# Transposes between the first modulation columns, ScalarE modulation in two-tile pieces, and later columns for the second modulation, in an eight-core adaLN transformer block

## The chip, the cores and the metric

The kernel runs on the eight cores of one Trainium2 chip. Each core computes 128 of the 1024 rows of the output; no core sends anything to another. The metric is the device time of the slowest core, in microseconds (us).

## What is computed

One transformer block with adaptive layer norm, all in fp32. A vector `c` of 256 numbers gives six modulation vectors of 256 each:

```python
mod = (_silu(L0_c) @ L0_wmod).reshape(L0_c.shape[0], 6, 1, -1)
sa, ca, ga, sb, cb, gb = (mod[:, 0], mod[:, 1], mod[:, 2], mod[:, 3], mod[:, 4], mod[:, 5])
ga = (2 * (ga >= 0) - 1) * jnp.maximum(jnp.abs(ga), 0.25)
gb = (2 * (gb >= 0) - 1) * jnp.maximum(jnp.abs(gb), 0.25)
h = _layernorm(x, axis=-1) * (1 + ca) + sa
x = x + ga * _L0_attn_ref(h, L0_attn_Wqkv, L0_attn_bqkv, L0_attn_Wout, L0_attn_bout)
h = _layernorm(x, axis=-1) * (1 + cb) + sb
x = x + gb * _L0_ffn_ref(h, ...)
```

`x` has 1024 rows of 256. Attention has 16 query heads of 16 and 4 key and value groups. The feed-forward part is a mixture of 8 experts of inner width 256, of which each row keeps the top two.

## The kernel before, in words

Every core gets `x` rolled so that its own 128 rows are tile 0, computes keys and values of all eight tiles of 128 rows, and queries for tile 0 alone. Five engines have an order written out by hand each, and semaphores are the only link between them. Every engine carries out its list strictly in order, so an instruction that waits holds all that stand behind it.

The places that the change touches, in the order of time:

- **Loads.** SyncE issues `first_sb`, two pairs of tiles of `x`, `w_mod_a` (512 KB, the weights of `sa` and `ca`), the other two pairs, `w_qkv`, the bias rows, small ones, `w_mod_b` (the other four modulation vectors), `w_out`, and the expert weights in four pairs. The second of these pairs waits for all transposes (`xT_full`), the third for `q_full` and `kv_full`.
- **Warm-up and first modulation.** TensorE runs 30 dummy products (`keep_warm`, L832, 128 columns, two records each in fp32) until `w_mod_a` is there. Then come four *columns* (L826): `sa` and `ca` as columns in PSUM bank 7, each of two one-column products, four records, with one dummy product between them. The last frees VectorE, which copies `shift_a` (L614) and makes `scale_a` = 1 + column (L615).
- **Normalised tiles.** VectorE takes statistics of each pair of tiles (L564, L569, L571), GpSimd the power -1/2 (L326), and VectorE normalises even tiles (L575), ScalarE odd ones (L411). The result is `xn`, which the profile calls `early`.
- **Transposes and modulation.** `transpose_half` (L860) transposes four tiles, two chunks of 128 columns each, into two PSUM banks. ScalarE modulates chunk 0 of the half (L418) and VectorE chunk 1 (L595), 128x512 each, at the same time. `project_half` (L870) then makes keys and values of the four tiles, after four more dummy products. Half 1 follows in the same way; the query product (L894) stands between its transposes and its projection.
- **Keys and queries as high and low parts.** `key_high` (L425), `query_high` (L432), `key_low`, `q_low`, their transposes (L880, L885) and copies out of PSUM (`query_operand` L438, `key_operand` L442).
- **Second modulation.** Two columns of `sb` stand on TensorE after the third group of these transposes (`mod_b_column(2, c)`, bank 2), and VectorE copies them (L664). Two columns of `cb` stand in `mod_b_scales`, the first entry of the table `BETWEEN`, between the second and the third product of exponent scores. VectorE makes `scale_b` of them (L720).
- **Maxima and scores.** `half_scores` (L927) makes scores of a query tile against half the keys, VectorE takes their maximum (L669) through three PSUM banks; `unit_scores` (L959) makes the scores again with the maximum taken off, and ScalarE takes the exponential (L475). The table `BETWEEN` says which other steps follow each `unit_scores`.

After that come the attention values, the output projection, the router and the experts; the change doesn't touch them.

Of the kernel before, what the change touches and what calls it, by code (L numbers as in the profile page):

```python
# [10 lines left out]
ALU = mybir.AluOpType  # L11
ACT = mybir.ActivationFunctionType
# [65 lines left out]
def adaln_block(nc, first, x, wmod_a, wmod_b, wqkv, rows, wout, rwt, bgu, bdown, wgu, wdown, out):  # L78

    with ExitStack() as ctx:  # L80
# [40 lines left out]
        def w_down(e):  # L121
# [88 lines left out]
        tanh_c, silu_step, silu_ready, mod_a_full, mod_a_ready, mod_b_full, mod_b_ready = map(  # L210
            sem, ("tanh_c", "silu_step", "silu_ready", "mod_a_full", "mod_a_ready", "mod_b_full", "mod_b_ready"))
# [189 lines left out]
        def _(act):  # L401
# [44 lines left out]
            modulate(0)  # L446
# [3 lines left out]
            modulate(1)  # L450
# [110 lines left out]
        def _(dve):  # L561
# [30 lines left out]
            def modulate(half):  # L592
                dve.wait_ge(mod_a_ready, 2)
                dve.wait_ge(xT_full, half + 1)
                nc.vector.tensor_scalar(hT[:, 1, half * BLK:(half + 1) * BLK], ps[:, 2 * half + 1, :], scale_a[:, 1:2],  # L595
                                        shift_a[:, 1:2], ALU.mult, ALU.add).then_inc(hT_dve, 1)
# [51 lines left out]
            modulate(1)  # L648
# [14 lines left out]
            dve.wait_ge(mod_b_full, 1)  # L663
            nc.vector.tensor_copy(shift_b[:, :], ps[:, 2, 0:C]).then_inc(mod_b_ready, 1)  # L664
# [45 lines left out]
            for n in range(H):  # L710
                if n >= HALF_FIRST:
                    half_max(n, 0)
                half_max(n, 1)
                if n == HPG // 2 - 1:
                    split_shift(1, 0, 0)
                if n % HPG == HPG - 1:
                    split_shift(n // HPG + 2, n // HPG, 1)
                if n == HPG - 1:
                    dve.wait_ge(misc_full, misc_count(("scale",)))
                    nc.vector.tensor_scalar(scale_b[:, :], ps[:, 7, 0:C], 1.0, None, ALU.add).then_inc(misc_free, 1)  # L720
                if n == 3 * HPG + 1:
                    normalise_heads(0)
# [99 lines left out]
        def _(pe):  # L822
# [10 lines left out]

            pe.wait_ge(warm_ready, 1)
# [11 lines left out]
            def mod_b_column(bank, i):  # L846

                pe.wait_ge(mod_b_in, 16)
                return columns(ps[:, bank, i % C:i % C + 1], w_mod_b, D + i * P)

            def transpose_half(half):

                for t in range(half * HALF, (half + 1) * HALF):
                    if t % 2 == 0:
                        pe.wait_ge(xn_dve, t // 2 + 1)
                    else:
                        pe.wait_ge(xn_act, t // 2 + 1)
                    for c in range(C):
                        at = (t % HALF) * P
                        last = nc.tensor.transpose(ps[:, 2 * half + c, at:at + P], xn[:, t, c * P:(c + 1) * P], ident)  # L860
                last.then_inc(xT_full, 1)

            def project_half(half):

                pe.wait_ge(hT_act, half + 1)
                pe.wait_ge(hT_dve, half + 1)
                for t in range(half * HALF, (half + 1) * HALF):
# [20 lines left out]
            transpose_half(0)  # L888
# [3 lines left out]
            transpose_half(1)  # L892
# [16 lines left out]
            for c in range(C):  # L909
                last = mod_b_column(2, c)  # L910
            last.then_inc(mod_b_full, 1)

            def half_scores(n, half):
# [10 lines left out]
                if at == 2:  # L924

                    pe.wait_ge(mod_b_ready, 1)
# [76 lines left out]
            def mod_b_scales():  # L1003
                misc_free_before(("scale",))
                for c in range(C):
                    last = mod_b_column(7, C + c)
                last.then_inc(misc_full, 1)

            def gate_chunk(b, c):

                pe.wait_ge(q_ready, G)
# [183 lines left out]
```

## Time and profile before

| | |
|---|---|
| time, median of 3 runs | 95.8 us (95.67 to 96.03) |
| the profiled execution's own time | 95.71 us |
| its span on the slowest core, 3 | 93.9 us (the others 92.5 to 93.7) |
| TensorE busy | 86.4 us, 92% of the span |
| VectorE, ScalarE, GpSimd busy | 58.5, 48.0, 42.8 us |
| chain that ended last | TensorE 69%, DMA 9%, ScalarE 9%, VectorE 7% |

The span runs from the first to the last instruction of the core; the time of the execution is 1.8 us more. In the rows, PE is TensorE's product and PEld its weight load, which overlaps the product before it; DVE is VectorE, ACT is ScalarE, SPq the queue of SyncE that issues transfers. A group of instructions is named by its line, what it writes and what it reads. In brackets stands how long the engine sat idle before it, and what ended that.

### The profile page before, as it was taken

How to read it: one execution, taken by the hardware profiler on the slowest of the kernel's cores; microseconds unless marked ns; L12 is line 12 of the kernel's file. 1: busy time of each engine (PE TensorE's matmuls, PEld its weight loads, DVE VectorE, ACT ScalarE, POOL GpSimd, SP SyncE). 2: the span in 40 equal slices, each digit the busy share in tenths (PEclk: the TensorE clock that was granted, in tenths of full speed). 3: DMA queues.
4: the chain of work that ended last, by engine and by line, in shares of the span. 5: the costliest groups of instructions: out<-in, count | busy, mean ns of one | idle time of the engine just before them, and what ended most of it. 6: DMA issues, size and time to landing. Idle time of an engine off the chain costs nothing.

```text
span 93.9 us, 1639 instructions; the slowest of 8 cores (92.5 to 93.9 us)
## 1 busy us (share of the span) xinstructions
PE 86.4 (92%) x537; PEld 67.1 (71%) x537; DVE 58.5 (62%) x167; ACT 48.0 (51%) x108; POOL 42.8 (46%) x46
## 2 busy tenths in 40 slices
PE   5999499999989999999999999999999999999960
PEld 5999498979968986446745437267998787788840
DVE  0560787597898899799768370843485793347120
ACT  5000223584686899897559778420232634436310
POOL 7931321200099979999998898393200000000000
PEclk9999999999999999999999999999999999999997
DMA  2699998988999202992000000000000000000001
GB/s 52 116 80 232 372 204 255 383 331 328 349 311 293 105 3 59 415 311 108 0 7 0 0 0 0 0 3 7 0 0 0 0 0 0 0 3 0 0 0 56
DMA packets 2648, 10.29 MB, mean 110 GB/s; under 512 B 440, under 2 KB 704, under 8 KB 1744
## 3 DMA queue, kind: packets, MB, share of 16 engines
q1 hardware_dynamic: 2640, 10.19, 35.4%
q8 instruction: 4, 0.07, 0.3%
q14 instruction: 4, 0.03, 0.1%
HBM read 10.06 MB, written 0.13 MB: 109 GB/s over the span
## 4 chain that ended last, share of the span: by engine, by line
PE 69%; DMA 9%; ACT 9%; DVE 7%; issue 2%; SPq 1%; DVEq 0%
DMA w_mod_a<-in_wmod_a 9%; PE ps L973 8%; PE ps L959 8%; PE ps L1119 7%; PE ps L832 5%; PE ps L927 4%; PE ps L870 4%; PE ps L981 4%; PE ps L1096 4%; PE ps L1101 4%; PE ps L1097 4%; DVE neg_half L669 4%; ACT probs L475 4%; PE ps L826 3%; PE ps L1065 2%
## 5 line engine op out<-in xcount | busy, mean ns | idle before, releaser
L669 DVE TENSOR_REDUCE neg_half<-ps 128x1 f32<-128x512 f32 x32 | 20.4, 684 | 2.9 <-PE ps L927 2.7
L475 ACT ACTIVATE probs<-ps 128x512 f32<-128x512 f32 (+1 forms) x40 | 18.7, 526 | 4.5 <-PE ps L959 4.5
L832 PE MATMUL ps<-warm 128*128 128x128 f32 x108 | 15.6, 299 | 1.0 <-DVE warm L599 1.0
L832 PEld LDWEIGHTS ps<-warm 128*128 128x128 f32 x108 | 14.4, 211 | 1.1 <-DVE warm L599 1.0
L959 PE MATMUL ps<-queries,keys 128*128 128x512 f32 (+1 forms) x40 | 14.1, 411 | 0.4 <-ACT probs L475 0.4
L959 PEld LDWEIGHTS ps<-queries,keys 128*128 128x128 f32 x40 | 7.1, 188 | 7.6 <-ACT probs L475 4.2
L368 POOL TENSOR_TENSOR queries<-early,gu_high 128x512 fp32r<-128x512 f32 x8 | 10.8, 1374 | 2.7 <-DVE gu_high L691 2.7
L927 PE MATMUL ps<-keys,queries 128*128 128x512 f32 x32 | 11.5, 422 | 0.0
L326 POOL TENSOR_TENSOR rstd<-var_eps,minus_half 128x2 f32<-128x2 f32 (+1 forms) x5 | 3.7, 735 | 10.8 <-DVE var_eps L571 10.8
L973 PE MATMUL ps<-probs,v_op 128*32 128x512 f32 x64 | 8.3, 603 | 0.0
L411 ACT ACTIVATE early<-x_sb,minus_mean,rstd 128x256 f32<-128x256 f32 x4 | 2.4, 600 | 9.1 <-DVE minus_mean L588 9.1
L539 ACT COPY probs<-ps 128x256 f32<-128x256 f32 x8 | 3.0, 372 | 7.8 <-PE ps L1110 7.7
L792 DVE SCALAR_TENSOR_TENSOR probs<-probs,ps 128x256 f32<-128x256 f32 x8 | 3.3, 417 | 5.4 <-ACT probs L532 5.4
L1096 PE MATMUL ps<-gu_high,keys 128*128 128x512 f32 x16 | 6.4, 400 | 0.0
L927 PEld LDWEIGHTS ps<-keys,queries 128*128 128x128 f32 x32 | 5.8, 188 | 0.8 <-issue 0.2
L691 DVE CAST gu_high<-early 128x512 fp32r<-128x512 f32 x8 | 5.6, 747 | 0.0
L368 POOL TENSOR_TENSOR gu_low_own<-gu_first,gu_high 128x512 fp32r<-128x512 f32 x4 | 5.1, 1283 | 0.7 <-ACT gu_high L489 0.6
L981 PEld LDWEIGHTS ps<-first_sb,attn_raw 128*128 128x128 f32 x32 | 3.9, 191 | 1.6 <-ACT queries L466 0.9
L1101 PE MATMUL ps<-gu_high,keys 128*128 128x512 f32 x16 | 5.0, 394 | 0.0
L564 DVE BATCH_NORM_STATS2 stats<-x_sb 128x6 f32<-128x256 f32 x8 | 3.0, 416 | 3.2 <-DMA x_sb<-in_x 3.2
L336 POOL TENSOR_SCALAR b_gu_raw<-b_gu_raw 40x256 f32<-40x256 f32 x1 | 0.9, 854 | 8.8 <-PE ps L927 8.8
L527 ACT ACTIVATE probs<-ps 128x256 f32<-128x256 f32 x8 | 3.1, 388 | 3.0 <-PE ps L1101 3.0
(141 smaller groups left out, 168.2 us busy)
## 6 DMA issues: line engine op xcount, KB each, us to landing
early<-in_wgu SPq DMA_DIRECT2D x3, 1024.0 KB, 6.8
x_sb<-in_x SPq DMA_DIRECT2D x4, 256.0 KB, 8.3
w_mod_b<-in_wmod_b SPq DMA_DIRECT2D x1, 1024.0 KB, 10.4
gu_first<-in_wgu SPq DMA_DIRECT2D x1, 1024.0 KB, 12.6
w_mod_b<-in_wdown SPq DMA_DIRECT2D x1, 1024.0 KB, 6.4
gu_first<-in_wdown SPq DMA_DIRECT2D x1, 1024.0 KB, 7.8
w_mod_a<-in_wmod_a SPq DMA_DIRECT2D x1, 512.0 KB, 8.6
w_qkv<-in_wqkv SPq DMA_DIRECT2D x1, 384.0 KB, 8.6
```

What stands on the lines that cost most here:

```text
L368: nc.gpsimd.tensor_tensor(gu_low[e][:, c, :], w_gu[e // 2][:, e % 2, c, :], gu_high[:, e, c, :].bitcast(F32), ALU.subtract).then_inc(gu_lo, 1)
L475: nc.scalar.activation(probs[:, quad % PROB_BUFS, kt % 4, cols], ps[:, MAX_BANKS + n % SCORE_BANKS, cols], ACT.Exp, scale=1.0 / HD).then_i ...
L669: nc.vector.tensor_reduce(neg_half[:, n, half:half + 1], ps[:, at % MAX_BANKS, :], AXIS_X, ALU.max, negate=True).then_inc(max_done, 1)
L691: nc.vector.tensor_copy(gu_high[:, e, c, :], w_gu[e // 2][:, e % 2, c, :]).then_inc(gu_hi_dve, 1)
L832: nc.tensor.matmul(ps[:, bank, 0:P], warm[:, :], warm[:, :], start=True, stop=True)
L927: nc.tensor.matmul(ps[:, at % MAX_BANKS, :], q_max[:, g, i, :], k_op[:, g // 2, half * BLK:(half + 1) * BLK], start=True, stop=True).then_ ...
L959: nc.tensor.matmul(ps[:, MAX_BANKS + n % SCORE_BANKS, cols], k_op[:, u // 2, kt * P:(kt + 1) * P], q_exp[:, u, heads, :].rearrange("p i t ...
L973: last = nc.tensor.matmul(ps[j * VW:(j + 1) * VW, 6, :], v_op[:, 4 * part + j, u, :], probs[:, quad % PROB_BUFS, j, :], start=(part == 0), ...
L981: last = nc.tensor.matmul(ps[:, 7, i * VW:i * VW + SUMS], attn_raw[:, u % 2, i * P:(i + 1) * P], add_parts, start=True, stop=True)
L1096: nc.tensor.matmul(ps[:, bank, :], h2_high[:, c, :], gu_high[:, e, c, :], start=False, stop=False)
L1101: last = nc.tensor.matmul(ps[:, bank, :], h2_low[:, c, :], gu_high[:, e, c, :], start=False, stop=(c == C - 1))
L1119: last = nc.tensor.matmul(ps[:, 0, 0:D], actT[:, e % 2, c, :], w_down(e)[:, c, :], start=False, stop=(e == EXPERTS - 1 and c == IC - 1))
```

## The change

Four edits, all in the hand-written order of three engines:

1. TensorE: the single dummy products between the four columns, and two behind them, go. Behind each column stand the two transposes of one tile (`transpose_tile`). Four dummy products still stand ahead of the first projection.
2. The copy of `shift_a` and the making of `scale_a` move from VectorE to ScalarE (as a bias of ones, from the tile `warm`).
3. ScalarE modulates both chunks of half 0, in pieces of two tiles (128x256); VectorE modulates nothing there. In half 1 both engines keep their chunk, in two pieces each. The projection waits for each pair of tiles by itself.
4. The `sb` columns move from ahead of the first `half_scores` to `mod_b_scales`, in bank 7, so that four columns stand there. VectorE's copy of `shift_b` moves to just ahead of `scale_b`.

```diff
@@ ScalarE
-            def modulate(half):
+            def modulation_columns():
+                act.wait_ge(mod_a_full, 1)
+                act.wait_ge(warm_ready, 1)
+                nc.scalar.copy(shift_a[:, :], ps[:, 7, 0:C]).then_inc(mod_a_ready, 1)
+                nc.scalar.activation(scale_a[:, :], ps[:, 7, C:2 * C], ACT.Identity, bias=warm[:, 0:1]).then_inc(mod_a_ready, 1)
+
+            def modulate(tp, chunks):
+
                 act.wait_ge(mod_a_ready, 2)
-                act.wait_ge(xT_full, half + 1)
-                nc.scalar.activation(hT[:, 0, half * BLK:(half + 1) * BLK], ps[:, 2 * half, :], ACT.Identity,
-                                     scale=scale_a[:, 0:1], bias=shift_a[:, 0:1]).then_inc(hT_act, 1)
+                act.wait_ge(xT_full, tp // 2 + 1)
+                at = (tp % 2) * 2 * P
+                for c in chunks:
+                    nc.scalar.activation(hT[:, c, tp * 2 * P:(tp + 1) * 2 * P], ps[:, 2 * (tp // 2) + c, at:at + 2 * P],
+                                         ACT.Identity, scale=scale_a[:, c:c + 1], bias=shift_a[:, c:c + 1]).then_inc(hT_act, 1)
...
             normalise(1)
-            modulate(0)
+            modulation_columns()
+            modulate(0, (0, 1))
+            modulate(1, (0, 1))
             normalise(2)
             normalise(3)
             key_high(0)
-            modulate(1)
+            modulate(2, (0,))
+            modulate(3, (0,))
@@ VectorE
             pair_variances(2)
-            dve.wait_ge(mod_a_full, 1)
-            nc.vector.tensor_copy(shift_a[:, :], ps[:, 7, 0:C]).then_inc(mod_a_ready, 1)
-            nc.vector.tensor_scalar(scale_a[:, :], ps[:, 7, C:2 * C], 1.0, None, ALU.add).then_inc(mod_a_ready, 1)
             pair_stats(3)
-            modulate(0)
             pair_variances(3)
...
             value_blocks(0)
-            modulate(1)
+            modulate(2)
+            modulate(3)
...
             value_blocks(1)
-            dve.wait_ge(mod_b_full, 1)
-            nc.vector.tensor_copy(shift_b[:, :], ps[:, 2, 0:C]).then_inc(mod_b_ready, 1)
...
                     dve.wait_ge(misc_full, misc_count(("scale",)))
-                    nc.vector.tensor_scalar(scale_b[:, :], ps[:, 7, 0:C], 1.0, None, ALU.add).then_inc(misc_free, 1)
+                    nc.vector.tensor_copy(shift_b[:, :], ps[:, 7, 0:C]).then_inc(mod_b_ready, 1)
+                    nc.vector.tensor_scalar(scale_b[:, :], ps[:, 7, C:2 * C], 1.0, None, ALU.add).then_inc(misc_free, 1)
@@ TensorE
             for i in range(2 * C):
                 last = columns(ps[:, 7, i:i + 1], w_mod_a, i * P)
-                if i < 2 * C - 1:
-                    keep_warm(5, 1)
-            last.then_inc(mod_a_full, 1)
-            keep_warm(5, 2)
+                if i == 2 * C - 1:
+                    last.then_inc(mod_a_full, 1)
+                last = transpose_tile(i)
+            last.then_inc(xT_full, 1)
...
             def project_half(half):
 
-                pe.wait_ge(hT_act, half + 1)
-                pe.wait_ge(hT_dve, half + 1)
                 for t in range(half * HALF, (half + 1) * HALF):
+                    if half == 0:
+                        pe.wait_ge(hT_act, C * (t // 2 + 1))
+                    else:
+                        pe.wait_ge(hT_act, C * (HALF // 2) + t // 2 - 1)
+                        pe.wait_ge(hT_dve, t // 2 - 1)
...
-            for c in range(C):
-                last = mod_b_column(2, c)
-            last.then_inc(mod_b_full, 1)
...
-                if at == 2:
-
-                    pe.wait_ge(mod_b_ready, 1)
...
             def mod_b_scales():
                 misc_free_before(("scale",))
-                for c in range(C):
-                    last = mod_b_column(7, C + c)
+                for i in range(2 * C):
+                    last = mod_b_column(i)
                 last.then_inc(misc_full, 1)
```

TensorE's list where `w_mod_a` has come in, before. `x2` counts instructions that stand in a row; the columns are the rows with `silu_rep,w_mod_a`, the transposes those with `first_sb,early`, the projection that with `w_qkv,early`.

```order
L832 MATMUL ps<-warm 128x128 x30
L826 MATMUL ps<-silu_rep,w_mod_a 128x1 x2
L832 MATMUL ps<-warm 128x128
...
L832 MATMUL ps<-warm 128x128 x2
L860 MATMUL ps<-first_sb,early 128x128 x8
L832 MATMUL ps<-warm 128x128 x4
L870 MATMUL ps<-w_qkv,early 128x128 x8
```

The same place after the change:

```order
L841 MATMUL ps<-warm 128x128 x30
L835 MATMUL ps<-silu_rep,w_mod_a 128x1 x2
L850 MATMUL ps<-first_sb,early 128x128 x2
...
L841 MATMUL ps<-warm 128x128 x4
L880 MATMUL ps<-w_qkv,early 128x128 x8
L850 MATMUL ps<-first_sb,early 128x128 x8
```

In both, column and filler alternate four times. The filler was one dummy product and is now one tile's two transposes, and the block of eight transposes behind the last column is gone.

ScalarE's list from the first normalised tiles to the queries, before:

```order
L411 ACTIVATE early<-x_sb,minus_mean,rstd 128x256 x2
L418 ACTIVATE early<-ps,shift_a,scale_a 128x512
L411 ACTIVATE early<-x_sb,minus_mean,rstd 128x256 x2
L425 CAST early<-k_f 128x16x2x16
L418 ACTIVATE early<-ps,shift_a,scale_a 128x512
L432 CAST qx<-q_f 128x4x32 x4
```

And after:

```order
L411 ACTIVATE early<-x_sb,minus_mean,rstd 128x256 x2
L418 COPY shift_a<-ps 128x2
L419 ACTIVATE scale_a<-ps,warm 128x2
L427 ACTIVATE early<-ps,shift_a,scale_a 128x256 x4
L411 ACTIVATE early<-x_sb,minus_mean,rstd 128x256 x2
L434 CAST early<-k_f 128x16x2x16
L427 ACTIVATE early<-ps,shift_a,scale_a 128x256 x2
L441 CAST qx<-q_f 128x4x32 x4
```

Six instructions stand where one stood ahead of the third normalised tile, and two where one stood ahead of the queries.

TensorE's list from the last key transposes ahead of the maxima to the third product of exponent scores, before (`w_mod_b` columns in two places):

```order
L880 MATMUL ps<-first_sb,early 128x128 x4
L826 MATMUL ps<-silu_rep,w_mod_b 128x1 x4
L927 MATMUL ps<-keys,queries 128x512
...
L959 MATMUL ps<-queries,keys 128x256 x2
L826 MATMUL ps<-silu_rep,w_mod_b 128x1 x4
L959 MATMUL ps<-queries,keys 128x256
L927 MATMUL ps<-keys,queries 128x512 x2
```

And after:

```order
L890 MATMUL ps<-first_sb,early 128x128 x4
L931 MATMUL ps<-keys,queries 128x512
...
L963 MATMUL ps<-queries,keys 128x256 x2
L835 MATMUL ps<-silu_rep,w_mod_b 128x1 x8
L963 MATMUL ps<-queries,keys 128x256
L931 MATMUL ps<-keys,queries 128x512 x2
```

The four products left the place ahead of the first half scores and stand with the other four, eight in a row.

## Rows read from the trace of the kernel before

**Rows 1.** The slowest core, us of span and mean granted clock

```profile
core 3: 93.9 us, clock 0.995
```

**Rows 2.** Chain that ended last, 2 to 22 us: start, us, what

```profile
2.08 8.61 DMA w_mod_a<-in_wmod_a
...
13.07 0.34 PE ps L826 x4
...
13.96 0.89 PE ps L860 x8
...
14.95 0.82 DVE early L595
...
15.91 2.04 PE ps L870 x16
...
19.05 0.78 ACT early L418
...
19.87 2.05 PE ps L870 x16
```

**Rows 3.** Timeline, columns to second projection: start, us, engine, line, out<-in

```profile
11.23 0.30 PEld L832 LDWEIGHTS ps<-warm 128*128 128x128 f32 x2
...
11.90 0.30 PEld L832 LDWEIGHTS ps<-warm 128*128 128x128 f32 x2
11.91 0.60 ACT L411 ACTIVATE early<-x_sb,minus_mean,rstd 128x256 f32<-128x256 f32 x1 [0.46 <-DVE minus_mean L588]
...
13.45 0.16 DVE L614 COPY shift_a<-ps 128x2 f32<-128x2 f32 x1 [0.18 <-PE ps L826]
...
19.87 2.05 PE L870 MATMUL ps<-w_qkv,early 128*128 128x128 f32 x16 [0.20 <-ACT early L418]
```

**Rows 4.** Groups of ScalarE instructions by form: busy us, mean ns

```profile
L418 ACT ACTIVATE early<-ps,shift_a,scale_a 128x512 f32<-128x512 f32 x2 | 1.5, 774 | 2.4 <-PE ps L860 2.4
L517 ACT ACTIVATE attn_raw<-ps,shift_b,scale_b 128x128 f32<-128x128 f32 x1 | 0.5, 457 | 1.7 <-PE ps L1073 1.7
L532 ACT ACTIVATE probs<-ps,half_score 128x256 f32<-128x256 f32 x8 | 3.7, 474 | 0.0
L542 ACT ACTIVATE exp_lg<-lg,minus_top 128x8 f32<-128x8 f32 x1 | 0.3, 301 | 1.0 <-DVE minus_top L765 1.0
L411 ACT ACTIVATE early<-x_sb,minus_mean,rstd 128x256 f32<-128x256 f32 x4 | 2.4, 600 | 9.1 <-DVE minus_mean L588 9.1
```

**Rows 5.** Timeline, two ScalarE instructions back to back

```profile
72.76 0.83 ACT L532 ACTIVATE probs<-ps,half_score 128x256 f32<-128x256 f32 x2
```

**Rows 6.** Timeline, from the last transposes to the first half scores

```profile
22.95 0.58 ACT L438 CAST queries<-ps 128x512 fp32r<-128x512 f32 x1
...
23.89 0.49 PE L927 MATMUL ps<-keys,queries 128*128 128x512 f32 x1
...
24.41 3.39 DVE L669 TENSOR_REDUCE neg_half<-ps 128x1 f32<-128x512 f32 x5 [0.19 <-PE ps L927]
```

**Rows 7.** Timeline, weight loads around the scale columns

```profile
29.74 0.98 PEld L826 LDWEIGHTS ps<-silu_rep,w_mod_b 128*128 128x128 f32 x8
30.64 0.19 PEld L959 LDWEIGHTS ps<-queries,keys 128*128 128x128 f32 x1
```

**Rows 8.** Busy time by stretch: window, us, PE, PEld, DVE, ACT, POOL, granted clock, DMA

```profile
13.40:14.90 1.50, 1.50 (x16) 1.50 (x16) 0.89 (x4) 0.00 (x0) 0.64 (x1) 1.00 0.72 183
28.40:32.20 3.80, 3.80 (x24) 3.43 (x25) 3.16 (x10) 2.79 (x7) 3.64 (x4) 1.00 0.66 226
32.20:36.60 4.40, 4.20 (x23) 3.27 (x22) 4.25 (x10) 4.40 (x13) 3.75 (x4) 1.00 0.01 2
92.00:94.00 2.00, 0.00 (x0) 0.00 (x0) 0.00 (x0) 0.00 (x0) 0.00 (x0) 0.74 0.18 66
```

**Rows 9.** Transfers by line: KB each, median us from issue to landing

```profile
w_qkv<-in_wqkv SPq DMA_DIRECT2D x1, 384.0 KB, 8.6
```

**Rows 10.** Timeline, the issue of `w_qkv`

```profile
5.28 1.18 SPq L274 DMA_DIRECT2D w_qkv<-in_wqkv  x1
```

More of the change, by code:

```diff
@@ L208, in adaln_block @@
             sem, ("warm_ready", "q_zero", "k_ones", "v_ones", "half_ready", "bgu_zero", "pick_ready"))
-        tanh_c, silu_step, silu_ready, mod_a_full, mod_a_ready, mod_b_full, mod_b_ready = map(
-            sem, ("tanh_c", "silu_step", "silu_ready", "mod_a_full", "mod_a_ready", "mod_b_full", "mod_b_ready"))
+        tanh_c, silu_step, silu_ready, mod_a_full, mod_a_ready, mod_b_ready = map(
+            sem, ("tanh_c", "silu_step", "silu_ready", "mod_a_full", "mod_a_ready", "mod_b_ready"))
         gates_full, gates_evac, gate_step, gates_ready, wout_gated, x_biased_ready = map(
@@ L590, in normalise_pair, with modulate @@
                 normalise(2 * tp, x_sb[:, 2 * tp, :], xn[:, 2 * tp, :])
-            def modulate(half):
+            def modulate(tp):
                 dve.wait_ge(mod_a_ready, 2)
-                dve.wait_ge(xT_full, half + 1)
-                nc.vector.tensor_scalar(hT[:, 1, half * BLK:(half + 1) * BLK], ps[:, 2 * half + 1, :], scale_a[:, 1:2],
+                dve.wait_ge(xT_full, HALVES)
+                at = (tp % 2) * 2 * P
+                nc.vector.tensor_scalar(hT[:, 1, tp * 2 * P:(tp + 1) * 2 * P], ps[:, 3, at:at + 2 * P], scale_a[:, 1:2],
                                         shift_a[:, 1:2], ALU.mult, ALU.add).then_inc(hT_dve, 1)
@@ L832, in keep_warm, with transpose_tile @@
                     nc.tensor.matmul(ps[:, bank, 0:P], warm[:, :], warm[:, :], start=True, stop=True)
+            def transpose_tile(t):
+                if t % 2 == 0:
+                    pe.wait_ge(xn_dve, t // 2 + 1)
+                else:
+                    pe.wait_ge(xn_act, t // 2 + 1)
+                for c in range(C):
+                    at = (t % HALF) * P
+                    last = nc.tensor.transpose(ps[:, 2 * (t // HALF) + c, at:at + P], xn[:, t, c * P:(c + 1) * P], ident)
+                return last
             pe.wait_ge(warm_ready, 1)
@@ L840, in _, with mod_b_column, project_half @@
                 last = columns(ps[:, 7, i:i + 1], w_mod_a, i * P)
-                if i < 2 * C - 1:
-                    keep_warm(5, 1)
-            last.then_inc(mod_a_full, 1)
-            keep_warm(5, 2)
-            def mod_b_column(bank, i):
+                if i == 2 * C - 1:
+                    last.then_inc(mod_a_full, 1)
+                last = transpose_tile(i)
+            last.then_inc(xT_full, 1)
+            def mod_b_column(i):
                 pe.wait_ge(mod_b_in, 16)
-                return columns(ps[:, bank, i % C:i % C + 1], w_mod_b, D + i * P)
-            def transpose_half(half):
+                return columns(ps[:, 7, i:i + 1], w_mod_b, D + i * P)
+            def project_half(half):
                 for t in range(half * HALF, (half + 1) * HALF):
-                    if t % 2 == 0:
-                        pe.wait_ge(xn_dve, t // 2 + 1)
-                    else:
-                        pe.wait_ge(xn_act, t // 2 + 1)
-                    for c in range(C):
[L859 to L863, printed above, removed]
-                pe.wait_ge(hT_act, half + 1)
-                pe.wait_ge(hT_dve, half + 1)
-                for t in range(half * HALF, (half + 1) * HALF):
+                    if half == 0:
+                        pe.wait_ge(hT_act, C * (t // 2 + 1))
+                    else:
+                        pe.wait_ge(hT_act, C * (HALF // 2) + t // 2 - 1)
+                        pe.wait_ge(hT_dve, t // 2 - 1)
                     at = (t % HALF) * 2 * KV
@@ L891, in _ @@
             project_half(0)
-            transpose_half(1)
+            for t in range(HALF, KT):
+                last = transpose_tile(t)
+            last.then_inc(xT_full, 1)
             for c in range(C):
@@ L1004, in mod_b_scales @@
                 misc_free_before(("scale",))
-                for c in range(C):
-                    last = mod_b_column(7, C + c)
+                for i in range(2 * C):
+                    last = mod_b_column(i)
                 last.then_inc(misc_full, 1)
             def gate_chunk(b, c):
+                pe.wait_ge(mod_b_in, 16)
                 pe.wait_ge(q_ready, G)
```

1 line of the change is left out of this document (removed).

## The prediction

> **What bounds the kernel now.** I read the cores first. Core 3 is the slowest with 93.9 us at a mean clock of 0.995 [rows 1], so its trace is the one to argue from. Then the chain that ended last [rows 2]. It begins with a transfer: `w_mod_a` lands at 2.08 + 8.61 = 10.69. From there on it is one string of dependent steps. The four columns end at 13.07 + 0.34 = 13.41; the eight transposes at 13.96 + 0.89 = 14.85; the modulation runs from 14.95 to 15.77; the first projection from 15.91 to 17.95. After that come the keys' addition and their high part (1.10 us from 17.95 to 19.05), ScalarE's second modulation from 19.05 to 19.83, and the second projection from 19.87 to 21.92. Third, the timeline at the start of the maxima [rows 6]: `half_scores` starts at 23.89, and VectorE's five maxima follow at 24.41 without a gap. Fourth, the busy time by stretch [rows 8]: from 28.40 to 32.20 TensorE is busy 3.80 of 3.80 us, and from 32.20 to 36.60 ScalarE 4.40 of 4.40. So TensorE bounds the first of these two and ScalarE the second. What lies behind has nothing new in it; a shift at 36.6 should arrive at the end.
>
> All sums are shifts against this execution, whose own time is 95.71 us; the median of the runs shown is 0.09 us above it. A measurement of this kernel can tell about 0.5% from no change, which is 0.48 us here: faster is below 95.32, slower is above 96.28.
>
> **Step A: up to the first projection.** In the stretch of the columns TensorE is paced by weight loads. From one dummy product's loads to the next one's it is 11.90 - 11.23 = 0.67 us for six loads [rows 3], that is 0.112 us each. A dummy product has two loads and so do the two transposes of a tile; the eight transposes took 0.89, or 0.111 each [rows 2]. So filler replaces filler at the same price, and the last column still ends at 13.41. The transposes are then over at 13.41 + 0.22 = 13.63 instead of 14.85. Must they wait for their tiles? The last of these tiles is finished by ScalarE at 11.91 + 0.60 = 12.51 [rows 3], and it is wanted at 13.41. No.
>
> Now ScalarE decides. VectorE's copy started 0.04 after the columns [rows 3]; I give ScalarE the same, 13.45. No row has a two-column ScalarE instruction out of PSUM. The nearest is one of 8 columns with a bias from a tile, 0.301 us [rows 4]. I take 0.07 from the copy's start to the next one's start and 0.30 for that one, so that both are done at 13.82; the ends of the bound are 0.2 and 0.6 us for the two together, the latter if nothing overlaps. The pieces are 128x256 with scale and bias from tiles. 128x512 took 0.774 and 128x128 took 0.457 [rows 4], which is 0.083 per hundred columns, so a piece takes 0.56. Two of ScalarE's 0.474 instructions ran in 0.83 [rows 5], so the second overlaps the first by 0.12, and pieces stand 0.44 apart. Starting at 13.85, the four end at 14.41, 14.85, 15.29 and 15.73. ScalarE released the second projection in 0.04 to 0.05 [rows 2]. The first projection starts at 14.90 instead of 15.91. Its second half wants the other pieces at 14.90 + 1.02 = 15.92 and they are there at 15.78. **A = -1.01.**
>
> Of the pieces the Trainium skill (ScalarE: Activation LUTs, What ACT_TABLE_LOAD costs) says that an instruction takes 186 ns plus 0.833 ns a column, each pointer operand adds about 93 ns, and neighbours overlap by about 93 ns. By that an estimate of a piece is 0.585 us and the spacing 0.49, the projection would start 0.07 later, and the forecast would be 0.07 higher; the rows decide.
>
> The weights of the projection must be there: `w_qkv` is issued at 5.28 [rows 10] and takes 8.6 us [rows 9], landing at 13.9, ahead of 14.90.
>
> **Step B: up to the second projection.** Ahead of the second projection TensorE was idle for 0.20 us, released by ScalarE [rows 3]. Its own work (transposes, query product) was therefore done at 19.67 and will be at 18.66. ScalarE's second modulation starts 1.10 after the first projection's end, at 16.94 + 1.10 = 18.04, and a 0.56 piece releases the projection at 18.65, since the projection no longer waits for all 512 columns. The other piece is there by 19.1 and is wanted at 19.7. **B = -0.20**, so the second projection starts at 18.66, 1.21 earlier. The normalised tiles of pairs 2 and 3 are no bound: VectorE loses the column copies and 0.8 us of modulation ahead of them.
>
> **Step C: `sb` columns taken away.** Ahead of the first half scores TensorE spent about 0.9 us on eight loads (price in step D), but the half scores also need ScalarE's copy of the queries, which ends at 22.95 + 0.58 = 23.53 [rows 6]. With 0.05 for the release they could start at 23.58 instead of 23.89. VectorE's first maximum, and the string behind it, move by the same. **C = -0.31.** The bounds are nothing and -0.9.
>
> **Step D: the same columns added later.** In `mod_b_scales` the eight loads of two columns stand from 29.74 to the next load at 30.64 [rows 7], 0.90 us. Eight more cost another 0.90, and there TensorE is busy all the time [rows 8] and the third product of scores, hence ScalarE's exponential, stands behind. VectorE waits for the same columns; its one extra copy, 0.16 at most like that of `shift_a` [rows 3], ends while TensorE makes the next half scores. I take the whole price. **D = +0.90.** The bounds are 0 (ScalarE hides it) and 0.90.
>
> GpSimd and the transfers: the expert weights' second pair is issued with `xT_full`, about 1.1 us earlier, and later pairs likewise; nobody waits for them in the chain.
>
> **Sum:** -1.01 - 0.20 - 0.31 + 0.90 = -0.62, so 95.71 - 0.62 = 95.09. I put down **95.1**; its own range is 94.8 to 95.4.
>
> **The rivals.**
>
> *ScalarE's pieces don't overlap.* Columns 0.2 + 0.3, pieces 0.60 each, the longest of this width [rows 4]: start 13.98, first pair released at 15.23 (-0.68), second pair at 16.43 where 16.25 was wanted (0.18 more), so -0.50 at the end of the first projection. TensorE is then ready at 19.17 and ScalarE releases at 18.54 + 0.65 = 19.19: -0.68. Sum -0.68 - 0.31 + 0.90 = -0.09, time **95.6**. Rows 5 speak against it; that two neighbours out of different PSUM banks may behave otherwise speaks for it. Chance 0.11.
>
> *C gives nothing.* If the string behind the maxima is held by something else in the queries' copies, only D is left of edit 4: -1.21 + 0.90 = -0.31, time **95.4**. Against it: VectorE's 0.19 us of idle time ended with the half scores [rows 6]. Chance 0.12.
>
> *D is hidden.* ScalarE is the bound from 32.2 on; if it had enough queued, the sum would be -1.52 and the time **94.2**. Against it: ScalarE is idle for 1.0 of the 3.8 us in which D falls, TensorE for none [rows 8]. Chance 0.07.
>
> *The clock falls (slower).* The change takes five dummy products out of the stretch ahead of the projection, puts transposes in their place, and leaves TensorE idle for some 0.4 us before the first projection (the last four dummy products have eight loads, 0.9 us, from 13.63 on). The granted clock is 1.00 (2.4 GHz) from 13.40 to 14.90, with the eight transposes in it, and falls below only at 92 to 94, at 0.74, with no product in the stretch [rows 8]. If it were granted at 1.2 GHz from the transposes on, the two projections, transposes and query product would double as long as it lasts; one projection alone costs 2.04 more [rows 2], for 95.09 + 2.04 = **97.1**, slower. It decides as soon as more than 1.2 us of these steps (96.28 less 95.09) runs at the low level. For it speaks only that filler products stood there at all. Chance 0.06.
>
> The Trainium skill (TensorE: Matmul & The Clock Gate, Part 4: PE-mode transpose) says that transposes don't engage the full clock, as they don't count as activity in the way that products do. By that rule the time would be the 97.1 of this rival. The trace speaks against it only as far as eight transposes in a row go.
>
> **How the numbers follow.** The forecast holds 0.64. Of its own range 94.8 to 95.4 most lies below 95.32: 0.54 faster, 0.10 same. Faster is 0.54 + 0.07 = 0.61. Same is 0.10 + 0.11 + 0.12 = 0.33. Slower is 0.06. The range 94.6 to 95.8 takes in the forecast, both rivals on its upper side, and the landing of `w_mod_a`, which starts the chain and differs among the cores; it leaves out the hidden D, the fallen clock and some of the tails.
>
> **What would show it.** On the slowest core, counted from the landing of `w_mod_a` (10.69 before): the last column ends 2.7 us after it, as before; the first projection starts 4.2 after (before 5.2); four ScalarE pieces of 0.56, 0.44 apart; the second projection starts 8.0 after (before 9.2) and TensorE hardly waits for it; half scores start 11.7 after (before 13.2), released by ScalarE's copy of the queries; 16 loads stand in `mod_b_scales`, 1.8 us; and from 32 us on everything is 0.6 earlier. The granted clock stays at 1.00. The forecast is wrong if the pieces stand 0.6 apart, if columns end later than 2.7, if the half scores wait for something else, or if ScalarE has no more idle time than before in the stretch of `mod_b_scales`.

## The result, and the profile after

The change takes 95.17 us (median of 20 runs); the kernel before, measured beside it on the same chip, 95.90 us (20 runs). The ratio is 0.9945, with a 95% interval of 0.9928 to 0.9963, that is about 0.53 us less. The ratios leave out executions in which a die ran at a lower clock, among them one of the change with 108.07 us and granted clocks of 0.81 to 0.85 on its cores 4 to 7; medians hold all of them. The profiled execution took 95.31 us, and its slowest core is again core 3:

```profile
core 3: 93.5 us, clock 1.000
```

`w_mod_a` landed 0.22 us later on this core than before, so all that follows is compared from the start of the first column: 10.82 before, 11.04 now. The timeline from there to the first projection (start, us, engine, line, out<-in):

```profile
11.04 0.58 PE L835 MATMUL ps<-silu_rep,w_mod_a 128*128 128x1 f32 x4 [0.64 <-DMA w_mod_a<-in_wmod_a]
11.37 0.29 PEld L850 LDWEIGHTS ps<-first_sb,early 128*128 128x128 f32 x2
...
11.99 0.28 PEld L850 LDWEIGHTS ps<-first_sb,early 128*128 128x128 f32 x2
...
13.51 0.16 ACT L418 COPY shift_a<-ps 128x2 f32<-128x2 f32 x1 [1.24 <-PE ps L835]
13.57 0.27 ACT L419 ACTIVATE scale_a<-ps,warm 128x2 f32<-128x2 f32 x1
13.59 1.05 PE L841 MATMUL ps<-warm 128*128 128x128 f32 x8
13.87 1.94 ACT L427 ACTIVATE early<-ps,shift_a,scale_a 128x256 f32<-128x256 f32 x4
...
15.04 1.13 PE L880 MATMUL ps<-w_qkv,early 128*128 128x128 f32 x8 [0.39 <-ACT early L427]
```

These rows answer to [rows 3]. A column and a tile's two transposes stand 11.99 - 11.37 = 0.62 apart, where a column and a dummy product stood 0.67 apart. ScalarE's copy starts 2.47 after the first column; VectorE's started 13.45 - 10.82 = 2.63 after it. The four pieces take 1.94 together, so with 0.56 for one they stand (1.94 - 0.56) / 3 = 0.46 apart. The first projection starts at +4.00 instead of 15.91 - 10.82 = +5.09. The chain that ended last, over the same stretch and on to 32 us:

```profile
14.34 0.56 ACT early L427
14.90 0.14 issue
15.04 2.02 PE ps L880 x16
17.06 0.87 PE ps L850 x8
17.93 0.86 PE ps L905 x4
18.80 2.06 PE ps L880 x16
...
21.96 0.49 ACT queries L447
22.46 0.14 issue
22.59 0.49 PE ps L931
23.11 3.40 DVE neg_half L677 x5
...
28.74 1.68 PE ps L835 x16
...
31.81 0.39 ACT probs L487
```

TensorE starts 0.14 after ScalarE's second piece has ended, and again 0.14 after the copy of the queries. From 15.04 to 20.86 it then works without a wait. The second projection is at +7.76 (before 19.87 - 10.82 = +9.05), the half scores at +11.55 (before +13.07, [rows 6]). The timeline of the place to which the columns went:

```profile
28.46 1.87 PEld L835 LDWEIGHTS ps<-silu_rep,w_mod_b 128*128 128x128 f32 x16
...
30.25 0.19 PEld L963 LDWEIGHTS ps<-queries,keys 128*128 128x128 f32 x1
...
30.45 0.16 DVE L728 COPY shift_b<-ps 128x2 f32<-128x2 f32 x1 [0.88 <-PE ps L835]
...
30.68 0.38 ACT L487 ACTIVATE probs<-ps 128x256 f32<-128x256 f32 x1 [0.84 <-PE ps L963]
```

Sixteen loads stand there, 30.25 - 28.46 = 1.79 to the next, against 0.90 in [rows 7]. VectorE waits 0.88 for the columns, ScalarE 0.84 for the product of scores behind them. The busy time by stretch, columns as in [rows 8]:

```profile
28.40:32.20 3.80, 3.80 (x29) 3.57 (x28) 2.65 (x11) 2.36 (x8) 3.04 (x3) 1.00 0.49 157
32.20:36.60 4.40, 4.20 (x23) 3.22 (x21) 4.24 (x12) 4.40 (x14) 3.48 (x3) 1.00 0.33 89
```

In the first stretch TensorE is still busy for 3.80 of 3.80, and ScalarE for 2.36 where it was busy for 2.79: the cost lies on TensorE, and ScalarE pays it by waiting. In the second ScalarE is full, as before. The exponential that starts at 31.81, +20.77, stood at 32.20, +21.38, before. That is 0.61 earlier, and it stays so to the end: from the first column to the end of the span it is 93.9 - 10.82 = 83.1 us before and 93.5 - 11.04 = 82.5 now.

One core shows a wait that core 3 doesn't have. Timeline of TensorE and VectorE on core 2:

```profile
10.56 0.58 PE L835 MATMUL ps<-silu_rep,w_mod_a 128*128 128x1 f32 x4 [0.40 <-DMA w_mod_a<-in_wmod_a]
...
10.84 0.41 DVE L587 TENSOR_SCALAR early<-x_sb,mean_var,rstd 128x256 f32<-128x256 f32 x1
...
11.31 0.44 PE L850 MATMUL ps<-first_sb,early 128*128 128x128 f32 x2 [0.16 <-DVE early L587]
```

The first tile's transposes wait for VectorE's normalised tile, and the other three columns now stand behind them. The tile was ready at 10.84 + 0.41 = 11.25, when the first column had started at 10.56; on core 3 the column starts at 11.04 and its tile was ready at 10.82. Everything on core 2 is 0.3 to 0.4 later: first projection +4.32.

### The profile page after: what moved, and what is told of

The parts are those of the page before. It is cut to its first block, busy times and chain, and to the rows that moved or that the text cites. A ratio compares the mean times of both kernels' runs of the same rounds, so it can differ in the third digit from the quotient of the medians.

```text
span 93.5 us, 1632 instructions; the slowest of 8 cores (92.0 to 93.5 us)
## 1 busy us (share of the span) xinstructions
PE 86.2 (92%) x527; PEld 66.8 (71%) x527; DVE 57.7 (62%) x165; ACT 49.6 (53%) x114; POOL 42.8 (46%) x46
## 4 chain that ended last, share of the span: by engine, by line
PE 65%; DVE 10%; ACT 10%; DMA 8%; issue 2%; POOL 1%; SPq 1%; ACTq 0%
PE ps L977 8%; DMA x_sb<-in_x 8%; PE ps L963 8%; PE ps L1124 7%; PE ps L931 5%; PE ps L880 4%; PE ps L985 4%; PE ps L1101 4%; PE ps L1106 4%; PE ps L1102 4%; DVE neg_half L677 4%; ACT probs L487 4%; PE ps L841 3%; DVE stats L576 2%; PE ps L1070 2%
## 5 line engine op out<-in xcount | busy, mean ns | idle before, releaser
L841 PE MATMUL ps<-warm 128*128 128x128 f32 x98 | 14.4, 311 | 1.0 <-DVE warm L612 1.0
L841 PEld LDWEIGHTS ps<-warm 128*128 128x128 f32 x98 | 13.9, 225 | 1.1 <-DVE warm L612 1.0
```

What stands on the lines that cost most here:

```text
L841: nc.tensor.matmul(ps[:, bank, 0:P], warm[:, :], warm[:, :], start=True, stop=True)
```

## The experiments

Kernels that ran on one chip share the runs of the kernel before; runs 1 to 4, 5 to 8 and 9 to 12 are such sets. Positions are counted from the start of the first column, in the profiled execution. The table has the cores that show neither a fall of the clock nor a wait for a transfer or for VectorE that the others don't have; in the rows of the runs 6 and 7 these are two cores of eight each, in that of run 9 three. A *fall* of the clock is a core whose mean granted clock in an execution is below 0.99. "gates" is ScalarE's copy at L510 (34.90 in the profile above), behind all that the change moves.

| kernel | first projection | second | half scores | gates |
|---|---|---|---|---|
| before | 5.01 to 5.09 | 8.98 to 9.06 | 12.99 to 13.07 | 24.22 to 24.31 |
| change | 3.91 to 4.00 | 7.68 to 7.76 | 11.47 to 11.55 | 23.60 to 23.72 |
| 1, `sb` at its old place | 3.92 to 3.99 | 7.70 to 7.75 | 11.71 to 11.76 | 22.96 to 23.05 |
| 2, edit 4 alone | as before | as before | 12.78 to 12.85 | 24.91 to 25.03 |
| 3, edit 1 alone | 4.15 to 4.22 | 8.11 to 8.19 | 12.13 to 12.20 | 23.38 to 23.48 |
| 6, both engines in pieces | 3.47 to 3.51 | 7.27 to 7.31 | 11.25 to 11.29 | 22.50 to 22.58 |
| 7, scale columns earlier | 3.92 to 3.99 | 7.68 to 7.75 | 11.69 to 11.76 | 22.54 to 22.62 |
| 9, 6 and 7 together | 3.45 to 3.51 | 7.24 to 7.32 | 11.23 to 11.30 | 22.04 to 22.09 |
| 12, `sb` left out | 3.91 to 4.00 | 7.68 to 7.76 | 11.47 to 11.55 | 22.70 to 22.82 |

**Run 1: the `sb` columns at their old place, all else changed.**

```diff
+            for c in range(C):
+                last = mod_b_column(2, c)
+            last.then_inc(mod_b_full, 1)
...
-                for i in range(2 * C):
-                    last = mod_b_column(i)
+                for c in range(C):
+                    last = mod_b_column(7, C + c)
```

> Edits 1 to 3 of the change, with the two sb columns left at their old place (bank 2, ahead of the first half scores). Theory (the columns cost 0.9 us in mod_b_scales and 0.2 to 0.3 us at the old place): about 0.65 us faster than the change itself, so 1.2 us faster than before, ratio 0.987. Rival (ScalarE hides the later columns, and the gain of the first stage was small): the ratio of the change, 0.994. Second rival (the first stage's gain depends on the columns being gone): above 0.994.

95.07 us (12 runs), ratio 0.990 [0.9867, 0.9934]. Between run 1 and the change the table has the steps C and D of the prediction apart: half scores 0.24 later with the columns ahead of them, gates 0.65 earlier. Edit 4 costs 0.65 net, and edits 1 to 3 alone are faster than the change.

**Run 2: edit 4 alone, on the kernel before.**

```diff
-                for c in range(C):
-                    last = mod_b_column(7, C + c)
+                for i in range(2 * C):
+                    last = mod_b_column(i)
```

> Edit 4 alone on the kernel before. Theory: 0.2 to 0.3 us are won ahead of the first half scores and 0.9 us are lost in mod_b_scales, so 0.6 to 0.7 us slower, ratio 1.007. Rival (the later columns are hidden): 0.2 to 0.3 us faster, ratio 0.997. Rival (the gain ahead of the half scores is nothing): 0.9 us slower, ratio 1.009.

96.45 us (8 runs), ratio 1.0055 [1.0036, 1.0074], slower. Half scores come 0.22 earlier, gates 0.69 later. These are nearly the two numbers of run 1, reached from the other side.

**Run 3: edit 1 alone.** The transposes go between the columns; VectorE keeps its half of the modulation, and both engines work on whole halves.

```diff
-                if i < 2 * C - 1:
-                    keep_warm(5, 1)
-            last.then_inc(mod_a_full, 1)
-            keep_warm(5, 2)
+                last = transpose_tile(i)
...
-            transpose_half(0)
```

> Edit 1 alone on the kernel before: the transposes stand between the columns, both engines modulate halves of 512 columns as before, VectorE after the statistics of the last pair. Theory: VectorE's modulation then waits for these statistics (they ended 0.6 us ahead of it before), so the first projection starts 0.7 us earlier, the second stage adds nothing: 0.7 us faster, ratio 0.993. Rival (the gain of the first stage is ScalarE's doing, and the transposes' order alone gives nothing): ratio 1.000. Rival (VectorE is not late): 1.2 us faster, ratio 0.987.

95.22 us (7 runs), ratio 0.9907 [0.9873, 0.994]. Timeline on core 3, first column at 10.87:

```profile
13.48 0.74 DVE L564 BATCH_NORM_STATS2 stats<-x_sb 128x6 f32<-128x256 f32 x2
13.68 0.78 ACT L418 ACTIVATE early<-ps,shift_a,scale_a 128x512 f32<-128x512 f32 x1 [1.61 <-PE ps L846]
14.14 0.79 DVE L595 TENSOR_SCALAR early<-ps,scale_a,shift_a 128x512 f32<-128x512 f32 x1
...
15.08 2.02 PE L880 MATMUL ps<-w_qkv,early 128*128 128x128 f32 x16 [0.61 <-DVE early L595]
```

Edit 1 gives 5.01 - 4.15 = 0.86 by itself, where I expected 0.7, and as much at the gates. VectorE's last statistics then hold its modulation until 14.14, and it releases the projection 0.47 after ScalarE could. Edits 2 and 3 take VectorE out of this place and give 0.24 more at the first projection, 0.43 at the second.

**Run 4: the change once more**, beside runs 1 to 3.

> The change itself on this chip, to stand beside the other three. Ratio 0.9945 as measured; within 0.993 to 0.996 if the chip matters little.

95.81 us (12 runs), ratio 0.9981 [0.9943, 1.002]. That is outside the 0.993 to 0.996 that I gave, and the sign isn't settled by this set alone; the interval overlaps the first one's. Among executions in which no core's mean clock was below 0.99 the medians are 95.85 before, 95.57 for the change, 94.81 for run 1: the last two are 0.76 apart, where the table says 0.65.

**Run 5: the change without the four dummy products ahead of the first projection.**

```diff
-            keep_warm(5, 4)
             pe.wait_ge(wqkv_in, 16)
```

> The change without the four dummy products ahead of the first projection, so TensorE is idle for 1.3 to 1.5 us there instead of 0.4. Theory (the modulation pieces release the projection, the dummies only fill): the first projection still starts 3.9 us after the first column, and the time is that of the change, ratio 0.994. Rival (the granted clock needs them): the clock falls to 0.5 within the first projection on most cores and the time is 1 to 3 us longer, ratio above 1.005.

97.86 us (7 runs), ratio 1.0125 [1.0024, 1.0225], slower. My theory fell. Busy time by stretch on core 1, then its timeline, TensorE alone:

```profile
13.00:14.00 1.00, 0.24 (x2) 0.00 (x0) 0.93 (x6) 0.97 (x4) 0.66 (x1) 0.84 0.95 195
14.00:15.00 1.00, 0.48 (x2) 0.51 (x3) 0.42 (x4) 1.00 (x3) 0.85 (x1) 0.50 0.83 281
```

```profile
14.52 3.75 PE L880 MATMUL ps<-w_qkv,early 128*128 128x128 f32 x16 [1.29 <-ACT early L427]
```

TensorE is idle for 1.29 us, the granted clock goes to 0.50 (1.2 GHz), and the projection takes 3.75 instead of 2.02. It starts at the same +3.92. On core 2, with the same idle time of 1.28, the clock stayed and every position is the change's. In the 7 executions 33 of 56 cores show a fall (a mean clock of 0.960 to 0.982), against 5 of 96 in run 4, which has the four products. So they don't move the first projection, and without them most cores fall.

**Run 6: run 1, with both engines modulating half 0 in two-tile pieces at once**, VectorE behind its last statistics.

```diff
-            modulate(0, (0, 1))
-            modulate(1, (0, 1))
+            modulate(0, (0,))
+            modulate(1, (0,))
@@ VectorE
             pair_stats(3)
+            modulate(0)
+            modulate(1)
```

> The kernel of e1 (sb columns at the old place), and in half 0 ScalarE and VectorE modulate one chunk each, in two-tile pieces, at the same time, VectorE after the statistics of the last pair. Theory (the first projection waits for two ScalarE pieces in a row, 0.56 + 0.44 us): it starts 3.5 us after the first column instead of 3.9, and the second projection 7.3 instead of 7.7; 0.4 us faster than e1, ratio 0.986. Rival (ScalarE's doing both chunks is worth its price, since VectorE's statistics then come late): the last transposes wait for their tiles and the second projection starts at 7.7 or later, ratio of e1, 0.990.

95.75 us (6 runs), ratio 0.9895 [0.9814, 0.9976]. Timeline on core 3:

```profile
13.83 1.02 ACT L427 ACTIVATE early<-ps,shift_a,scale_a 128x256 f32<-128x256 f32 x2
13.83 0.99 DVE L608 TENSOR_SCALAR early<-ps,scale_a,shift_a 128x256 f32<-128x256 f32 x2
...
14.52 1.69 PE L880 MATMUL ps<-w_qkv,early 128*128 128x128 f32 x13
```

Both engines start together at 13.83 and the projection follows 0.69 later, 0.45 earlier than in run 1, and keeps it to the gates. Only the cores 3 and 7 have this. On the cores 0 and 6 the first projection is at +3.68 and on the cores 1 and 2 at about +4.0: on core 1 VectorE was still at its last statistics (its pieces start at 13.86, ScalarE's at 13.54). The time doesn't show the gain: the ratio is run 1's, and the two executions without a fall took 95.34 and 95.44 where run 1's have a median of 94.81.

**Run 7: run 1, with the scale columns in bank 5 ahead of the first shift transposes.**

```diff
             half_scores(2, 1)
+            mod_b_scales()
             shift_rows(0, 0)
```

> The kernel of e1, and the two cb columns stand ahead of the first shift transposes, in bank 5, where TensorE waits some 0.6 us for VectorE's maxima, instead of in mod_b_scales. Theory (a column pair costs what of its 0.9 us finds no wait): 0.25 us at the new place, 0.9 at the old, so 0.65 us faster than e1, ratio 0.983; from the first half scores to the gates' copy 10.6 us instead of 11.25. Rival (the stretch is bound by ScalarE or VectorE anyway, columns are hidden): ratio of e1, 0.990.

95.53 us (6 runs), ratio 0.980 [0.9693, 0.9907]. Gates 0.42 earlier than in run 1, where I expected 0.65. First TensorE and ScalarE of run 1 on core 3 (half scores at 22.39), then TensorE of run 7 on core 5 (half scores at 21.69):

```profile
26.90 0.41 PE L957 MATMUL ps<-first_sb,qx 128*128 128x128 f32 x2 [0.65 <-DVE qx L716]
...
30.14 0.39 ACT L487 ACTIVATE probs<-ps 128x256 f32<-128x256 f32 x1 [0.20 <-PE ps L970]
30.68 0.38 ACT L487 ACTIVATE probs<-ps 128x256 f32<-128x256 f32 x1 [0.16 <-PE ps L970]
```

```profile
25.36 0.95 PE L835 MATMUL ps<-silu_rep,w_mod_b 128*128 128x1 f32 x8
26.18 0.41 PE L956 MATMUL ps<-first_sb,qx 128*128 128x128 f32 x2
```

The shift product stands 26.90 - 22.39 = 4.51 behind the half scores without the columns and 26.18 - 21.69 = 4.49 with them. So at the new place they cost nothing. What is gained by their absence at the old one is 0.42 and not 0.90: run 1's ScalarE waits for TensorE 0.20 and 0.16 us there, and in run 7 these two waits are gone, so ScalarE sets the pace. One more thing holds a core up, and not by the clock. VectorE on core 4:

```profile
18.24 0.42 DVE L635 TENSOR_TENSOR k_f<-ps,rows_all 128x256 f32<-128x256 f32 x1 [2.27 <-DMA rows_all<-in_rows]
```

It waits for the bias rows, and the second projection of that core is at +8.93, at a clock of 1.00. In run 9 core 4 has the same wait with 1.28 and its second projection at +8.50.

**Run 8: run 1 with 38 dummy products at the start instead of 30.**

> The kernel of e1 with 38 dummy products in the warm-up instead of 30, so that TensorE is not idle ahead of the first column. Theory (the granted clock of a core falls to 0.5 for some us where TensorE was idle while w_mod_a was late): no core shows a mean clock between 0.94 and 0.99 in any run; without such runs the time is 0 to 0.6 us longer than e1's, as the warm-up ends at 11.2 to 12.2 us. Rival (the falls come from elsewhere): about 4 runs in 10 have such a core, as in e1 to e4.

96.15 us (12 runs), ratio 0.9972 [0.9933, 1.0011]. No core of the 12 executions shows a fall of the clock; of run 1's 12 executions five do. The price is larger than I gave: the dummies' end now delays the columns (they start at 11.05 to 12.49), 1.3 us over run 1's undisturbed 94.81. What it buys is that nothing else is late by then: the first projection is at +3.91 or +3.92 on all eight cores.

**Run 9: runs 6 and 7 in one kernel.** Both diffs above together.

> Run 6 and run 7 in one kernel: the sb columns at their old place, the first half modulated by both engines in two-tile pieces, the scale columns in bank 5 ahead of the first shift transposes. Theory (the two savings lie one behind the other on TensorE and add): from the first column the first projection at 3.5, half scores at 11.25, gates' copy at 22.1 (22.5 of run 6 less the 0.4 of run 7), so 0.85 below run 1, about 94.0 in executions without a fall of the clock, ratio 0.980. Rival 1 (they overlap, since an earlier start only meets the next engine): gates' copy at 22.5, ratio 0.985. Rival 2 (VectorE modulating ahead of its last statistics makes the second half late): ratio over 0.99.

94.62 us (6 runs), ratio 0.9872 [0.9799, 0.9944]. Gates at +22.04 to +22.09 on the cores 3, 5 and 6: there the two savings add (0.45 + 0.42 = 0.87, measured 0.92 from run 1). On the other five they are at +22.20 to +23.95. Executions without a fall have a median of 93.99, those with one 95.18, three of each. Run 7 had two without a fall, 94.22 and 94.43, on another chip, whose kernel before was 0.3 slower in such executions (95.94 against 95.66). So the time of the slowest core doesn't show what the pieces on both engines add to run 7. Timeline of TensorE and busy time by stretch on core 1, which had one:

```profile
11.35 0.58 PE L837 MATMUL ps<-silu_rep,w_mod_a 128*128 128x1 f32 x4 [0.43 <-DMA w_mod_a<-in_wmod_a]
12.12 0.44 PE L852 MATMUL ps<-first_sb,early 128*128 128x128 f32 x2 [0.20 <-DVE early L587]
...
14.47 1.91 PE L843 MATMUL ps<-warm 128*128 128x128 f32 x8
```

```profile
13.00:14.00 1.00, 1.00 (x12) 1.00 (x11) 0.96 (x5) 0.53 (x1) 0.00 (x0) 1.00 0.85 224
14.00:15.00 1.00, 1.00 (x7) 1.00 (x7) 0.97 (x6) 0.55 (x3) 0.64 (x1) 0.50 1.17 319
```

TensorE had been idle for `w_mod_a` and for the first tile, and the clock is at 0.50 from 14 us on, though the engine is then busy without a gap. The four dummies take 1.91 instead of 1.05.

**Run 10: run 9 with 34 dummy products at the start.**

```diff
-WARM_UP = 30
+WARM_UP = 34
```

> Run 9 with 34 dummy products at the start in place of 30. Run 8 had 38 and no fall of the clock in 12 executions, at 1.3 us over run 1's undisturbed time. Theory (the falls come on cores where TensorE stands idle between the dummies and the first columns, and 4 dummies more, 0.13 us each, cover half of what 8 do): a core with a fall in 1 or 2 of 8 executions where run 9 has one in half of them; undisturbed time 0.3 to 0.6 over run 9's, median about the same as run 9's. Rival (only the full 8 dummies cover the gap, 4 merely delay): falls as often as in run 9, and 0.5 slower.

94.32 us (6 runs, 93.84 to 94.61), ratio 0.9861 [0.9836, 0.9886]. No fall in six executions. It is the lowest median of all kernels here, 1.3 us below the kernel before by the ratio. Timeline of core 5:

```profile
10.60 0.51 PE L837 MATMUL ps<-silu_rep,w_mod_a 128*128 128x1 f32 x4
```

The columns follow the dummies without a wait here; on core 3 TensorE still idled 0.53 us for `w_mod_a`. The undisturbed time is 0.33 over run 9's and the median of all 0.30 below it. With six executions each, three of run 9's with a fall, that order isn't settled.

**Run 11: the 30 dummy products at the start replaced by 60 transposes.**

```diff
-            keep_warm(5, WARM_UP)
             pe.wait_ge(first_in, 16)
+            for _ in range(2 * WARM_UP):
+                nc.tensor.transpose(ps[:, 5, 0:P], warm[:, :], ident)
```

> The change, with its 30 dummy products of 512 columns at the start replaced by 60 transposes of a 128x128 tile. Theory (the granted clock rises on dummies because they are matmuls that multiply, and a transpose is work of the same kind for the gate): granted clock 1.00 from about the same time as in the change, time within 0.5 of the change. Rival (transposes do not raise the clock, or too short a run of them does not): TensorE at 0.50 through the columns and the first projection until about 20 us, the first projection's products at twice their time, 2 to 4 us slower, ratio to before 1.02 or more.

96.75 us (6 runs), ratio 1.011 [1.0077, 1.0142]: slower, but by neither theory's reason. Timeline of the start on core 5, then its busy time by stretch:

```profile
3.10 9.07 PE L856 MATMUL ps<-first_sb,warm 128*128 128x128 f32 x59 [3.10 <-DMA first_sb<-in_first]
```

```profile
7.00:8.00 1.00, 1.00 (x6) 1.00 (x5) 0.93 (x6) 0.00 (x0) 0.00 (x0) 1.00 1.04 384
8.00:9.00 1.00, 1.00 (x11) 1.00 (x10) 0.93 (x6) 0.00 (x0) 0.71 (x1) 1.00 1.02 391
```

(The dummy products have 128 columns, not the 512 of the expectation.) The transposes wait for `first_sb` (3.10), so they end at 12.17 on this core and the columns start at 11.2 to 12.2. I had left that out. The pace rises on them from 6 or 7 records a microsecond to 11. The busy time by stretch of the change itself, core 3, shows the same step on dummy products, which began at 1.04:

```profile
5.00:6.00 1.00, 1.00 (x7) 1.00 (x6) 0.93 (x5) 0.00 (x0) 0.13 (x2) 1.00 0.79 78
6.00:7.00 1.00, 1.00 (x11) 1.00 (x10) 0.12 (x1) 0.00 (x0) 0.71 (x1) 1.00 0.80 70
```

Behind it every position of run 11 is the change's (+3.91, +7.68, +11.47, +23.59 to +23.63), on all eight cores, and no core in six executions falls. The rule of the Trainium skill (TensorE: Matmul & The Clock Gate, Part 4: PE-mode transpose) that transposes don't engage the full clock doesn't hold for these fp32 transposes.

**Run 12: the change without its `sb` columns.** It leaves out the shift of the second modulation.

```diff
-                for i in range(2 * C):
+                for i in range(C, 2 * C):
```

> The change without the 8 products of the sb columns; it leaves out the shift of the second modulation, so its time is that of less work. Theory (step D: the columns cost what their loads take, since TensorE does not wait at their new place): gates' copy 0.90 earlier from the first column than in the change, 22.7 in place of 23.6, time 0.9 below the change, ratio about 0.985. Rival (they lie beside a wait of ScalarE, so part of them was hidden): gates' copy 0.0 to 0.4 earlier, ratio 0.990 to 0.994.

94.43 us (6 runs), ratio 0.9881 [0.9826, 0.9936]. Timeline of the weight loads, core 3:

```profile
27.85 0.98 PEld L835 LDWEIGHTS ps<-silu_rep,w_mod_b 128*128 128x128 f32 x8
28.75 0.19 PEld L963 LDWEIGHTS ps<-queries,keys 128*128 128x128 f32 x1
```

The loads take 0.90 and the gates come 0.90 earlier than in the change. D has no hidden part. (Run 7 took away the other two columns and gained 0.42: the first 0.90 is had in full, the next only in part.)

## Why the prediction held, and where it missed

It was 95.1 with chances of 0.61, 0.33 and 0.06; the runs beside it gave 95.17, faster by 0.55% with an interval of 0.37% to 0.72%. That lies just beyond the 0.5% bound, and run 4's interval reaches no change at all: the case "same" was close.

- **A, forecast -1.01, measured -1.09.** Two sizes were off in opposite senses. "The last column still ends at 13.41" was wrong: a column and a tile's transposes take 0.62 where a column and a dummy product take 0.67, three times over, and ScalarE's copy came 0.16 earlier than forecast. The release in "0.04 to 0.05" was wrong by 0.09: it took 0.14. The kernel before had both, 0.04 from ScalarE ahead of the second projection and 15.91 - 15.77 = 0.14 from VectorE ahead of the first, and the prediction took the wrong one. The rest was 0.56 and 0.46 against 0.56 and 0.44 for the pieces, and 0.36 from the copy to the first piece against 0.40. The spacing lies between the row's 0.44 and the 0.49 that the prediction estimated from the Trainium skill (ScalarE: Activation LUTs, What ACT_TABLE_LOAD costs); the piece itself is the row's 0.56.
- **"Must they wait for their tiles? No."** This failed as a statement on the kernel. It was read off the last tile on core 3, and it is the first tile that binds, on cores where it is ready later than `w_mod_a`: core 2 of the change is 0.3 to 0.4 late by it, and in run 4 the cores 4 and 7.
- **B, -0.20, measured -0.20** (8.98 - 7.68 less 5.01 - 3.91). TensorE no longer waits there.
- **C, -0.31, measured -0.23.** The releaser is the copy of the queries, as forecast, and again takes 0.14 and not 0.05. Runs 1 and 2 give 0.24 and 0.22 for it.
- **D, +0.90, measured +0.90** in run 12 by itself, and 1.79 - 0.90 = 0.89 in the loads of the profile.
- **Sum:** -1.09 - 0.20 - 0.23 + 0.90 = -0.62, the forecast to the hundredth, but only because the errors of A and C (0.08 each) cancel. That is luck. The gates say 24.22 - 23.60 = 0.62, the ratio 0.53.
- **The rivals.** Pieces that don't overlap: out, 0.46 apart. C gives nothing: out, by runs 1 and 2. D hidden: out, by run 12. The clock: at 1.00 on core 3, and transposes are no danger (run 11). But I wrote that for it "speaks only that filler products stood there at all", and my expectation of run 5 took the last four dummies as mere filler. Without them 33 of 56 cores fell. So falls of the clock in this stretch are real, but no run shows a part of the transposes in them: run 11 has none, and run 4 has 5 in 12 executions where the kernel before has 11 in 25.

What stays open is what makes one core fall and the next not. Falls are in all kernels here with 30 dummies, the one before too (11 of 25 executions in the first set, 3 of 20 for the change beside the result, besides the one of 108.07 us). The kernels with 4 or 8 dummies more, or with the transposes that ended at 12.17, have none in 24 executions. In the profiled executions with 30 dummies and with the last four, all seven cores that fell had first waited for `w_mod_a`, for 0.32 to 1.48 us. But 28 others had waited too and didn't fall, core 7 of run 4 for 1.68 us. In run 5 three cores fell without such a wait. No run set that idle time alone.

## What to carry to other kernels

Put work that is ready, and costs the same slots, where filler stands between dependent steps. Check on every core when its inputs are there, the first of them above all, since the columns now wait behind it. Moving work off one wait is worth only what the next releaser allows (0.23 of 0.90 here), and costs its full price where the engine is never idle: price both ends before moving. Before taking filler away ahead of a wait, measure with it gone, for it may pay for the clock behind it. And look at all eight cores: what run 9 wins on three of them isn't seen in the time of the slowest.

## What the runs showed of the hardware

- The granted clock can go to 0.50 on one core alone and stay there while TensorE is busy without a gap (run 9, core 1: 1.00 in the slice from 13, 0.50 in that from 14).
- Fp32 transposes bring TensorE's pace up as products do, from 6 or 7 to 11 records a microsecond, with the granted clock at 1.00 in the rows on both sides of the step.
- A release from ScalarE to TensorE took 0.14 us in the change, after idle times of TensorE of 0.39 and 0.43 us. In the kernel before one took 0.04, after an idle time of 0.20. What makes the difference isn't shown.
- Eight weight loads more cost 0.90 us where TensorE had no wait (run 12), and nothing where it had waited 0.65 us for VectorE (run 7, up to the shift product).
